# Half of a mask as full rows, one set of centred weights on GpSimd, and a new order of TensorE's front and attention 1

### Which function is being tuned?

```python
x = x + _L0_conv_ref(_gn(x), mat1, mask, Alpha, 1, 1)      # einsum('bchw,ocr,rhw->bohw', x, mat1 * Alpha, mask), 8 masks
x = x + _L1_conv_ref(_gn(x), qkv_w, qkv_b, out_w, out_b)   # attention 1: one head of 64 over 256 pixels
t = _to_tokens(x)
t = t + _L2_attn_ref(_ln_t(t), Wq, Wk, Wv, Wo)             # attention 2: 8 heads of 8, rotary, causal
t = t + _L2_ffn_ref(_ln_t(t), Wg, bg, W1, b1, W2, b2)      # mixture 1: 8 experts 64 -> 256 -> 64, top 2, gelu
t = t + _L3_attn_ref(_ln_t(t), Wk, Wq, Wv)                 # attention 3: one head, causal
t = t + _L3_ffn_ref(_ln_t(t), Wr, br, ln_g, ln_b, W1, b1, W2, b2)   # mixture 2: 8 experts, top 2
```

### What was edited?

Two of the four pairs of masks come from memory as full rows of all 128 partitions (`mask_full`), and only two are spread by TensorE. The convolution's own image product (`fold`) stands behind the mask steps. The changed weights of mixture 1 are made by GpSimd as a difference of the weights and their first row, which a broadcast transfer puts on all partitions (`w1_first`). The weight products of mixture 2 go from the middle of mixture 1 into the end of attention 2, with the banks 4 and 5. The warm-up products are placed anew, and the order of some steps changes.

```diff
+SPREAD = 2
-        mask_rows = sb("mask_rows", [128, 2 * HW])
+        mask_rows, mask_full = sb("mask_rows", [128, HW]), sb("mask_full", [128, NJ - SPREAD, HW])
...
-        W1_BANKS = ((1, 7), (0, 0))
-        WARM = {"start": 13, "masks": 1, "variance": 2, "convolved": 1, "group": 4}
-        MASK_BANKS = (1, 2, 3, 5)
+        W1_BANKS = (4, 5)
+        WARM = {"start": 8, "masks": 3, "variance": 3, "group": 7}
+        MASK_BANKS = (1, 2)
...
             sp.dma_start(packs["conv"][:, :], a["conv"]).then_inc(load["conv"], 16)
+            sp.dma_start(mask_full[:, :, :], a["mask"].rearrange("p (j x) -> p j x", j=NJ)[:, SPREAD:, :]).then_inc(ld.mask_full, 16)
             sp.dma_start(packs["front"][:, :], a["front"]).then_inc(load["front"], 16)
...
+            sp.dma_start(packs["late"][:, :], a["late"]).then_inc(load["late"], 16)
             for r in range(2):
                 sp.dma_start(w1[0][half_rows(r), :, :].rearrange("p e k -> p (e k)"), a["w1_2"][half_rows(r), EP * HID * r:EP * HID * (r + 1)])\
                     .then_inc(ld.w1_2, 16)
-            sp.dma_start(packs["late"][:, :], a["late"]).then_inc(load["late"], 16)
+                sp.dma_start(w1_first[half_rows(r), :, :].rearrange("p e k -> p (e k)"),
+                             a["w1_2"][0:1, EP * HID * r:EP * HID * (r + 1)].to_broadcast([C, EP * HID])).then_inc(ld.w1_first, 16)
...
             for h in range(HALF):
                 ln_root(gp, 0, h)
+            gp.wait_ge(ld.w1_2, 32)
+            gp.wait_ge(ld.w1_first, 32)
+            for i in range(2):
+                part_of = slice(2 * i, 2 * i + 2)
+                gp.tensor_tensor(wc1[0][:, part_of, :], w1[0][:, part_of, :], w1_first[:, part_of, :], ALU.subtract).then_inc(s.w1[0], 1)
             ln_root(gp, 1, 0)
...
-            for j in range(NJ):
+            for j in range(SPREAD):
                 for r in range(2):
...
-            pe.wait_ge(load["front"], 16)
-            for h in range(HALF):
-                pe.matmul(bank(4)[half_rows(h), 0:PX], fold[half_rows(h), :], Xg[half_rows(h), PX * h:PX * h + PX],
-                          start=True, stop=False, skip_group_check=True)
             for j in range(NJ):
                 pe.wait_ge(s.conv_w, j + 1)
                 pe.wait_ge(s.xm, j + 1)
...
+            pe.wait_ge(load["front"], 16)
+            for h in range(HALF):
+                last = pe.matmul(bank(4)[half_rows(h), 0:PX], fold[half_rows(h), :], Xg[half_rows(h), PX * h:PX * h + PX],
+                                 start=False, stop=True, skip_group_check=True)
             last.then_inc(s.y_ps, 1)
...
-            keep_warm(pe, 0, WARM["convolved"])
...
             bias_products()
-            keep_warm(pe, 5, 1)
             first_v()
             first_scores()
             centred_weights()
+            keep_warm(pe, 0, 3)
             first_base()
-            first_weights(0, 0)
-            first_weights(0, 1)
             first_turned(0)
             first_turned(1)
-            first_weights(0, 2)
             first_values(0)
-            first_weights(0, 3)
             first_values(1)
             second_tokens(0)
             mask_first(0)
             second_tokens(1)
+            mask_first(3)
             second_projected(0)
             second_projected(1)
-            mask_first(3)
...
             turned_scores(1)
+            first_weights(0)
             projected(0)
-            valued(1, 0)
+            first_weights(1)
             pe.wait_ge(b.t, 1)
...
+            valued(1, 0)
             valued(1, 1)
+            first_weights(2)
+            first_weights(3)
             mix_turn(pe, 0)
-            first_weights(1, 0)
             mix_logits(pe, 0)
             mix_hidden(pe, 0, 0, 0)
             mix_hidden(pe, 0, 0, 1)
             mix_hidden(pe, 0, 1, 0)
-            first_weights(1, 1)
             projected(1)
...
             mix_hidden(pe, 1, 0, 0)
+            mix_hidden(pe, 1, 0, 1)
             mix_fold(pe, 0, 0)
             mix_fold(pe, 0, 1)
-            mix_hidden(pe, 1, 0, 1)
-            first_weights(1, 2)
-            first_weights(1, 3)
             mix_outputs(pe, 1, 0, 0)
             mix_hidden(pe, 1, 1, 0)
+            third_turn(pe, 0)
             mix_gates(pe, 1)
-            third_turn(pe, 0)
...
-            keep_warm(pe, 2, 1)
             third_scores(pe, 0)
-            keep_warm(pe, 2, 1)
...
             third_projected(pe, 1)
-            keep_warm(pe, 2, 1)
             mix_turn(pe, 2)
...
             first_exp(1)
+            base_out()
+            first_turned_out()
             centred_out()
-            base_out()
-            first_weights_out(0, 0)
-            first_turned_out()
-            first_weights_out(0, 1)
             raw_out(0)
...
             for j in range(NJ):
-                dve.scalar_tensor_tensor(out=xm[:, j, :], in0=Xg[:, :], scalar=mv0[:, 0:1], in1=bank(MASK_BANKS[j])[:, 0:HW],
+                if j == SPREAD:
+                    dve.wait_ge(ld.mask_full, 16)
+                mask = bank(MASK_BANKS[j])[:, 0:HW] if j < SPREAD else mask_full[:, j - SPREAD, :]
+                dve.scalar_tensor_tensor(out=xm[:, j, :], in0=Xg[:, :], scalar=mv0[:, 0:1], in1=mask,
                                          op0=ALU.subtract, op1=ALU.mult).then_inc(s.xm, 1)
...
             mix_tokens(dve, 0)
+            inverse(1)
             mix_turned_copy(dve, 0)
-            inverse(1)
+            late_weights_out(0)
+            late_weights_out(1)
             mix_largest(dve, ch, 0)
...
             second_residual(1)
-            late_weights_out(0)
...
             third_scale(dve, 0)
-            late_weights_out(1)
             third_turned(dve, 0)
```

More of the change, by code:

```diff
@@ L96, in build @@
         Xg = sb("Xg", [128, HW])
-        mask_rows = sb("mask_rows", [128, 2 * HW])
+        mask_rows, mask_full = sb("mask_rows", [128, HW]), sb("mask_full", [128, NJ - SPREAD, HW])
         packs = {p: sb("pack_" + p, [128, width(p)]) for p in PACKS if p != "mask"}
-        w1 = [sb("w1_2", [128, EP, HID]), sb("w1_3", [128, EP, HID])]
+        w1, w1_first = [sb("w1_2", [128, EP, HID]), sb("w1_3", [128, EP, HID])], sb("w1_first", [128, EP, HID])
         w2 = [sb("w2_2", [128, E, CH, C]), sb("w2_3", [128, E, CH, C])]
@@ L192, in build @@
         ld, s, n, b, m = Signals(), Signals(), Signals(), Signals(), Signals()
-        ld.x, ld.w1_2, ld.w1_3, ld.w2_2, ld.w2_3, ld.stored = sems("ld_", "x w1_2 w1_3 w2_2 w2_3 stored")
+        ld.x, ld.mask_full, ld.w1_first, ld.w1_2, ld.w1_3, ld.w2_2, ld.w2_3, ld.stored = sems("ld_", "x mask_full w1_first w1_2 w1_3 w2_2 w2_3 stored")
         ld.b1 = [sem(f"ld_b1_{l}") for l in range(2)]
@@ L202, in build @@
         s.wc_ps, s.wc, s.wg_ps, s.wg, s.turn_lng, s.b1T = sems("", "wc_ps wc wg_ps wg turn_lng b1T")
-        s.w1_ps, s.w1 = ([sem(f"{name}_{l}") for l in range(2)] for name in ("w1_ps", "w1c"))
+        s.w1_ps, s.w1 = sem("w1_ps"), [sem(f"w1c_{l}") for l in range(2)]
         def attention_signals(prefix):
@@ L302, in mix_hidden @@
                     pe.wait_ge(m.hid, 4 * (k - 1) + 2 * step + 2)
+                elif step == 1:
+                    pe.wait_ge(s.w1[1], 2)
             for i in range(CH * part, CH * part + CH):
@@ L434, in third_turn @@
                 pe.wait_ge(g3.t, 1)
-            else:
-                pe.wait_ge(s.w1[1], 2)
             pe.transpose(a3_bank(A3_X, PX), xn3[:, h, :, :].rearrange("p d c -> p (d c)"), ident).then_inc(n.x3_ps, 1)
@@ L494, in third_residual, with w1_at @@
                                      op0=ALU.mult, op1=ALU.add).then_inc(g3.t, 1)
-        W1_BANKS = ((1, 7), (0, 0))
-        def w1_at(l, e):
-            return bank(W1_BANKS[l][e // 2])[:, HID * (e % 2):HID * (e % 2) + HID], e % 2 == 0
-        WARM = {"start": 13, "masks": 1, "variance": 2, "convolved": 1, "group": 4}
-        MASK_BANKS = (1, 2, 3, 5)
+        W1_BANKS = (4, 5)
+        def w1_at(e):
+            return bank(W1_BANKS[e // 2])[:, HID * (e % 2):HID * (e % 2) + HID], e % 2 == 0
+        WARM = {"start": 8, "masks": 3, "variance": 3, "group": 7}
+        MASK_BANKS = (1, 2)
         FILLS = 15
@@ L623, in _ @@
             pe.wait_ge(load["mask"], 16)
-            for j in range(NJ):
+            for j in range(SPREAD):
                 for r in range(2):
-                    last = pe.matmul(bank(MASK_BANKS[j])[half_rows(r), 0:HW], ones[ROW * j:ROW * j + 1, 0:C],
-                                     mask_rows[ROW * j:ROW * j + 1, HW * r:HW * r + HW], start=True, stop=True, tile_position=(ROW * j, C * r))
+                    at = C * r + ROW * j
+                    last = pe.matmul(bank(MASK_BANKS[j])[half_rows(r), 0:HW], ones[at:at + 1, 0:C], mask_rows[at:at + 1, :],
+                                     start=True, stop=True, tile_position=(at, C * r))
             last.then_inc(s.mask_ps, 1)
@@ L640, in _ @@
                 for h in range(HALF):
```

(35 more changed lines are left out.)

### What did one profiled run look like?

One profiled execution on the slowest core, in us unless ns is written; L12 is line 12 of the kernel. 1 busy time (PEld: TensorE's weight loads), 2 busy tenths in 40 slices (PEclk: granted clock), 3 DMA queues, 4 the chain that ended last, 5 costly groups with the idle time before them and its releaser, 6 DMA issues.

```text
span 70.9 us, 1748 instructions; the slowest of 8 cores (69.8 to 70.9 us)
## 1 busy us (share of the span) xinstructions
PE 64.5 (91%) x675; PEld 41.9 (59%) x675; DVE 36.1 (51%) x127; ACT 31.2 (44%) x70; POOL 19.9 (28%) x61
## 2 busy tenths in 40 slices
PE   5999997999989997896999999999979999999950
PEld 2332562576545662554677786777634897788830
DVE  0210833440376279275598557636585774593340
ACT  0814002257443603628964534179201597537500
POOL 6667005750033000003006001490038306803000
PEclk9999999999999999999999999999999999999999
DMA  0959899983000000000000000000000000000000
GB/s 3 201 139 198 175 203 230 185 303 139 0 0 5 0 0 14 0 0 0 0 5 0 9 0 0 0 6 13 0 0 0 0 0 0 0 9 19 0 0 19
DMA packets 2244, 3.32 MB, mean 47 GB/s; under 512 B 724, under 2 KB 1724, under 8 KB 2236
## 3 DMA queue, kind: packets, MB, share of 16 engines
q1 hardware_dynamic: 2160, 3.20, 20.3%
q0 software_dynamic: 64, 0.01, 0.2%
q10 hardware_dynamic: 12, 0.01, 0.1%
HBM read 3.13 MB, written 0.07 MB: 45 GB/s over the span
## 4 chain that ended last, share of the span: by engine, by line
PE 84%; DVE 6%; ACT 3%; issue 2%; POOL 1%; DVEq 0%
PE PS L306 13%; PE PS L389 12%; PE PS L235 12%; PE PS L744 6%; PE PS L363 3%; PE PS L410 3%; ACT b_P L1039 3%; PE PS L834 3%; PE PS L825 3%; PE PS L660 2%; PE PS L641 2%; PE PS L759 2%; PE PS L798 2%; PE PS L487 1%; PE PS L277 1%
## 5 line engine op out<-in xcount | busy, mean ns | idle before, releaser
L246 POOL TENSOR_TENSOR ln_rstd<-ln_mv,nhalf 128x1 f32<-128x1 f32 x8 | 4.4, 551 | 27.0 <-DVE ln_mv L241 27.0
L235 PE MATMUL PS<-const-bfloat16-1.0 128*128 128x512 bf16 x29 | 11.1, 495 | 0.8 <-PEq L1374 0.8
L314 ACT ACTIVATE m_hid<-PS 128x512 f32<-128x512 f32 x16 | 8.8, 592 | 4.3 <-PE PS L306 4.3
L306 PE MATMUL PS<-m_xT,wc 64*128 64x128 f32 x128 | 10.5, 287 | 0.0
L389 PE MATMUL PS<-m_hid,w 128*64 128x128 f32 x128 | 9.2, 280 | 0.0
L306 PEld LDWEIGHTS PS<-m_xT,wc 64*128 64x128 f32 x128 | 8.6, 187 | 0.5 <-issue 0.3
L389 PEld LDWEIGHTS PS<-m_hid,w 128*64 128x64 f32 x128 | 6.8, 136 | 1.6 <-issue 1.1
L399 DVE SCALAR_TENSOR_TENSOR m_tmp<-PS,pack_late,m_gb 128x128 f32<-128x128 f32 x16 | 4.9, 346 | 5.5 <-ACT m_gb L368 3.1
L235 PEld LDWEIGHTS PS<-const-bfloat16-1.0 128*128 128x128 bf16 x29 | 3.4, 124 | 5.1 <-issue 4.5
L357 POOL COPY m_spread<-m_gate 128x512 f32<-128x512 f32 x4 | 2.4, 609 | 9.7 <-DVE m_gate L352 9.7
L1180 DVE TENSOR_REDUCE b_turned<-PS 128x8 f32<-128x1024 f32 (+1 forms) x2 | 3.5, 1761 | 1.8 <-PE PS L795 1.4
(11 more groups left out here) (198 smaller groups left out, 112.5 us busy)
## 6 DMA issues: line engine op xcount, KB each, us to landing
w<-in_w_dram SPq DMA_DIRECT2D x4, 256.0 KB, 6.5
w<-in_w_dram SPq DMA_DIRECT2D x2, 512.0 KB, 9.0
pack_attn<-in_attn_dram SPq DMA_DIRECT2D x1, 240.0 KB, 3.2
pack_late<-in_late_dram SPq DMA_DIRECT2D x1, 152.0 KB, 6.6
pack_conv<-in_conv_dram SPq DMA_DIRECT2D x1, 130.0 KB, 2.5
Xg<-in_x_dram SPq DMA_DIRECT2D x1, 128.0 KB, 2.2
pack_front<-in_front_dram SPq DMA_DIRECT2D x1, 97.5 KB, 3.2
pack_attn<-in_attn_dram SPq DMA_DIRECT2D x1, 97.5 KB, 3.3
```

Of the source, the lines that this page charges most:

```text
L235: pe.matmul(bank(at), one.to_broadcast([128, 128]), one.to_broadcast([128, 512]), start=True, stop=True, skip_group_check=True)
L246: gp.tensor_tensor(lrstd[:, i, h, 0:1], mv[:, i, h, 1:2], nhalf[:, 0:1], ALU.pow).then_inc(n.rstd[i], 1)
L306: last = pe.matmul(bank(HID_BANK + 2 * step + r)[:, PX * i:PX * i + PX], wc1[l][half_rows(r), e, 128 * c:128 * c + 128], xpT[half_rows(r), ...
L314: act.activation(hid[:, k, at:at + 2 * CH, :].rearrange("p i x -> p (i x)"), bank(HID_BANK + 2 * step + r), ACT.Gelu)\
```

### What were the times without the change?

| | before |
|---|---|
| time, median of 3 | 72.79 us (72.77 to 72.89) |
| the profiled execution's own time | 72.74 us |
| its span on the slowest core | 70.9 us |
| TensorE products busy | 64.5 us (91%), 675 |
| VectorE / ScalarE / GpSimd busy | 36.1 / 31.2 / 19.9 us |
| TensorE's share of the chain that ended last | 84% |
| moved by DMA | 3.32 MB |

### What happened to the run time?

The kernel now needs 12.2% more time.

| | before | after |
|---|---|---|
| time, median | 72.78 us | 81.68 us |
| ratio, 95% interval | | 1.122 (1.116 to 1.128) |
| profiled execution, its span | 72.74, 70.9 us | 81.66, 79.9 us |
| TensorE products busy | 64.5 us, 675 | 71.2 us, 648 |
| granted clock, mean by core | 0.996 to 1.000 | 0.865 to 0.953 |

What follows compares the result with a forecast made beforehand. Where the change acts, TensorE's program order was taken to set the time. Gains and losses of 1.0 + 0.9 - 0.2 + 0.2 + 0.3 = 2.2 us gave 70.6 us, range 69.3 to 71.9.

Steps and rivals of the forecast that it cites:

- three removed warm-ups: In and around attention 3: three warm-ups of 0.32 us go, one of them on the path, 0.3 us gained.
- the subtractions on GpSimd: Two 128x512 subtractions, about 2.4 us together, wanted only by mixture 1; at most a slower VectorE, 0.2 us lost.
- The front: Program start to convolution: fewer warm-ups and half the mask products let masked images start near 5 us; 1.0 us gained.
- Attention 1: First-weight products of 1.01, 0.58 and 0.58 us leave TensorE, three new warm-ups take back about 0.65; 0.9 us gained.
- The weight products of mixture 2: Their 2.2 us move in and behind attention 2, partly covered by a wait, the rest delaying mixture 1; net 0.2 us gained.
- The strongest other side: Slow products through the convolution, delayed mask and weights, moved work adding its full 2.2 us: 73.4 us; chance of slower 0.06.

### Why was the prediction wrong?

**The main cause.** The change makes the kernel 8.9 us slower (72.78 to 81.68) because TensorE's granted clock falls from 1.00 to 0.50, that is from 2.4 to 1.2 GHz, in two stretches: on every core of the profiled execution, beginning between 18.1 and 23.7 us, at the end of attention 1 and in attention 2, and on five of eight, the slowest among them, beginning between 55.3 and 57.8 us, in attention 3 and mixture 2. With six warm-ups added in attention 1, the three removed warm-ups of attention 3 put back, and the GpSimd subtractions held back until VectorE's additions were done, no core fell in any execution and the kernel took 73.15 us; this is the repaired kernel of the paragraphs below. These repairs add work and take none away, and gave back 8.5 us. The forecast of 70.6 us counted only the length of TensorE's list, and never that the same products keep its clock up.

**The first fall.** The prediction said that the subtractions on GpSimd cost "at most a slower VectorE beside them: 0.2 us lost". This step failed. Their own size was right, 2.51 us against 2.4. But VectorE's two additions beside them took 0.81 and 0.88 us instead of 0.26 each, 1.17 us more, and they are on the path; TensorE waited 0.80 and 0.70 us for them, in a stretch that had also lost 2.2 us of first-weight products. On the slowest core the way from the rotary product to the first exponential took 9.74 us instead of 6.12, so some 2.4 us of the 3.62 are left for the clock. Four groups of products behind the additions show 2.2 us of it: they took 0.90, 1.17, 0.96 and 2.02 us instead of 0.55, 0.69, 0.58 and 1.07. With the subtractions later and nothing else changed the kernel took 76.75 us, and six of eight cores lost this fall. With warm-ups in place of the lost products alone it took 82.12 us (78.35 to 82.18), and seven of eight kept it. Both were needed. With all warm-ups but the subtractions left where they were, 4 of 32 cores were free of falls; with both, 32 of 32. And without the six warm-ups in attention 1, five of 24 profiled cores fell before their own subtractions had begun, as core 1 of the changed kernel at 18.1 us, its subtractions starting at 18.96; with them, none of 32. With the subtractions later the additions took 0.26 us each again. They were not slowed in proportion but held: each ended 0.11 us or so after one of the subtractions did, at 22.61 and 23.86 us, and on core 5, where one addition met the subtractions at another point, it took 1.32 us and ended at 23.98 us, the subtractions at 23.87. The Trainium skill, GPSIMD Engine Reference, section Specifications, names contention of GpSimd's SBUF interfaces with VectorE instructions that have two SBUF inputs; the trace agrees, as the additions, which read two such inputs, more than tripled, and the product that takes one input from PSUM kept its 0.41 us.

**The second fall.** The prediction took three removed warm-ups of 0.32 us in and around attention 3 as a gain of 0.3 us, with one of them on the path. The chain before held all three, but waits stand behind them, and as a length the 0.3 us was right: from the first hidden product of mixture 1 to the end of the last residual, a core without them whose clock held took 32.90 us (35.27 to 68.17), and one with them 33.21 us (35.90 to 69.11). What failed is that it gave them no other worth. It was the dearest step. With only these three put back the kernel took 76.52 us instead of 81.68. On the slowest core the stretch from the first turn of mixture 2 to the end lost 5.85 us.

**The front.** Forecast: a gain of 1.0 us, with the convolution starting near 7.2 and ending near 8.7 us. Measured on the slowest core: it started at 8.07 us, took 1.82 us instead of 1.30 and ended at 9.89, later than the 9.51 before. With the old front put back into the repaired kernel the time fell from 73.15 to 72.61 us, so the new front costs about 0.5 us. The masked images were indeed begun early, at 5.55 instead of 7.28 us, and were ready at about 7.2. The step that failed is how long TensorE stays slow. The 7.2 us come out as 4.3, half of the 0.62 us of sixteen mask products, and six warm-ups of 0.44 us. The warm-ups did take 0.44 us each (2.67 us), but the eight mask products took 1.06 us instead of 0.31, and the convolution behind them was slow as well. Before, behind 13 unbroken warm-ups, the sixteen mask products had taken the 0.62 us and the next warm-ups 0.25 each. On two of the eight cores the six warm-ups took 1.48 us, and the convolution started at about 6.3.

**Attention 1.** Forecast: a gain of 0.9 us. In the repaired kernel the way from the query product to the rotary product took 8.68 us against 9.46 before, a gain of 0.78, with six more warm-ups in it. In the changed kernel, without them, it took 8.37 us on the slowest core, a gain of 1.09. This held.

**The weight products of mixture 2.** Forecast: 0.2 us net gain from their new place in attention 2. In the repaired kernel the way from the first exponential of attention 2 to attention 3's mask product took 19.58 us (47.14 - 27.56) against 19.00 (47.07 - 28.07): 0.6 us lost. It forecast a delayed first turn and regained time later, and both came: 1.24 us lost up to the first hidden product, 0.66 regained. The size was off. Part of it, by the chain, is VectorE's new order, in which the denominators of attention 2's second half come before the copy that the hidden products wait for; no run changed this alone. The chain of the repaired kernel:

```profile
32.79 1.05 PE PS L835 x32
...
33.87 0.31 DVE b_den L1184 x2
...
34.21 0.95 DVE b_R L1186
35.16 0.25 DVE m_xT L286
```

Without falls of the clock, then, the change's gains and losses nearly cancel. By the chain of the repaired kernel the front loses 0.3 us (0.5 by the times with the new and the old front), attention 1 gains 0.8 and the weight products lose 0.6, against a forecast of 2.2 us in all.

**The strongest other side** that the prediction named was slow products through the convolution and a delayed mask, for 73.4 us. Slow products were the right kind of danger and were there, but it looked for them only in the front, and the 8.5 us were lost later. The delayed mask came on one of 48 profiled cores with the new front: in the kernel with only the three warm-ups of attention 3 put back, the mask rows landed at 6.97 us, TensorE waited 1.08 us within the convolution, and the clock was at 0.50 from about 10.25 to 13.75 us.

The Trainium skill, TensorE: Matmul & The Clock Gate, Part 1, says that the clock gate is set by how busy TensorE has lately been and knows a half and a full state; by that rule the trace agrees, as windows without a change in them show 0.50 or 1.00 and nothing else, and the clock fell where TensorE had lost products or waited longer for VectorE.

### What carries over to other kernels?

Before taking products from a tuned TensorE list, look at how thin the stretch becomes on every core, and not only at the chain: here 0.96 us of warm-ups removed cost 5.2 us. Before moving work to an idle GpSimd, look at what VectorE does at that moment; a two-input operation of 0.26 us on SBUF tensors ended only when the 1.27 us GpSimd instruction beside it had, and a wait on the right signal was enough to end that. When a kernel gets slower with fewer instructions, read the granted clock of all cores first.

### What did the runs show of the hardware that was not expected?

- The fall needs no long idle time. Core 5 of the changed kernel had TensorE busy 3.56 of the 4 us before 20 us, with waits of 0.39 and 0.32 us as the longest, and stood at half clock from about 20.3 us on. The same program falls on one core at 18.1 and on another at 23.7 us, and on some twice and on others once, and the time is that of the core that fares worst.
- Once down, the clock of the changed kernel stayed at 0.50 for 7 to 11 us in the first stretch and for 10 to 14 us in the second, though TensorE was busy for all of 24 to 28 us on core 2. In other runs single falls were over after some 3.5 us (21.75 to 25.25 us on core 6 with the warm-ups of attention 3 put back).
- VectorE's addition with two SBUF inputs waited out the GpSimd instruction that ran when it came. Beside subtractions of 1.27 us each it took 0.81, 0.88 or 1.32 us instead of 0.26 and ended 0.11 us or so after one of them, while an instruction with one input from PSUM kept its 0.41 us.
- Early in the program the record of the granted clock says 1.00 while a 512-column warm-up takes 0.44 us; later ones take 0.22 to 0.25. For the first microseconds the durations are to be read, not the record.
